# Row maxima to the shift's row: 52 of 64 transposing products replaced by two DMA hops in a two-layer cross-attention kernel

### What does this kernel compute?

```python
def _L0_xattn_ref(x, context, Wq, Wk, Wv, Wo, bo, gamma, beta):      # layer 0, head width 64
    h = _layernorm(x, gamma, beta)
    Q = (h @ Wq).reshape(B, NQ, 16, 64)
    K = (context @ Wk).reshape(B, NC, 16, 64)
    V = (context @ Wv).reshape(B, NC, 16, 64)
    attn = jnp.einsum('bihd,bjhd->bhij', Q, K)
    attn = jax.nn.softmax(attn, axis=-1) * 64 ** (-0.5)
    vals = jnp.einsum('bhij,bjhd->bihd', attn, V).reshape(B, NQ, 1024)
    return x + vals @ Wo + bo

def _L1_xattn_ref(x, encoder_out, norm_w, wq, wkv, wout):            # layer 1, head width 32
    xn = x * jax.lax.rsqrt(jnp.mean(x * x, axis=-1, keepdims=True) + 1e-5) * norm_w
    q, (k, v) = xn @ wq, split(encoder_out @ wkv)
    q, k = l2_normalized(_rotate(q)), l2_normalized(_rotate(k))
    attn = jax.nn.softmax(jnp.einsum('bqhd,bkhd->bhqk', q, k) * jnp.sqrt(32.), axis=-1)
    return x + jnp.einsum('bhqk,bkhd->bqhd', attn, v).reshape(B, 1024, 512) @ wout
```

### What does the change do?

Three things change together for 13 of the 16 half-turns of layer 0 in each batch (turns 1 to 6, and the second half of turn 0), 52 of 64 in all:

- VectorE's last reduction writes `neg_rows` (partition, head, tile) and not the spread `neg_max`; the `T` entry becomes a `rows` entry, on which only the DMA queue acts. It writes the maxima to DRAM in runs of four numbers, waits for that write, and reads the two rows of 512 numbers back into rows 0 and 64 of `shift`. The 8 products of 64 columns and ScalarE's copy are gone for them, and the scores wait for the second hop in their place.
- The four queries in a run must be neighbours. So all `R` products, of all 64 half-turns, take every fourth query as their stationary operand, where they took 128 neighbouring ones. ScalarE's copy for the `T` entries that remain undoes this order with a strided write.
- `shift` is zeroed once at the start. As the `T` entries leave the plan's list of work, the choice of the work banks for the entries beside them is made anew by the same rule.

```diff
+def by_products(t, half):
+    return TURN[t][2] == 7 or (TURN[t][2], half) == (0, 0)
+
+def shifts_loaded(t, half):
+    return sum(not by_products(i, half) for i in range(t + 1) if TURN[i][1] == 0)
...
         for i, st in enumerate(half):
+            for e in beside[i]:
+                if e.kind == "T" and not by_products(e.t, e.i):
+                    e.kind = "rows"
...
+    shift_rows = nc.dram_tensor("shift_rows_dram", (G0, S), F32, kind="Internal").ap()
...
+        neg_rows = sb("neg_rows", [P, G0, HT], F32R)
...
+            def send_shift(t, half):
+                out_no = shifts_loaded(t, 0) + shifts_loaded(t - (half == 0), 1)
+                sp.wait_ge(neg_max_ok, 2 * turn0_no(t) + half + 1)
+                with nc.allow_non_contiguous_dma("runs of four maxima"):
+                    sp.dma_start(shift_rows[:, tokens(half)].rearrange("h (p j) -> p h j", j=HT), neg_rows[:, :, :].bitcast(F32)).then_inc(shift_out, 16)
+                sp.wait_ge(shift_out, 16 * out_no)
+                sp.dma_start(shift[t % 2][0:D0 + 1:D0, tokens(half)].bitcast(F32), shift_rows[:, tokens(half)]).then_inc(shift_in[half], 16)
+
             def entry(e):
-                if e.kind == "den":
+                if e.kind == "rows":
+                    send_shift(e.t, e.i)
+                elif e.kind == "den":
...
-                    mm = pe.matmul(maxima_banks(e)[:, h, :], high[0, "q", par][r, tile(half * HT + qt)], high[0, "k", par][r, tokens(n)],
+                    mm = pe.matmul(maxima_banks(e)[:, h, :], high[0, "q", par][r, half * HALF + qt:(half + 1) * HALF:HT], high[0, "k", par][r, tokens(n)],
                                    start=True, stop=True)
...
-                        wait_freed(pe, ITEM["T", t, n])
+                        if by_products(t, n):
+                            wait_freed(pe, ITEM["T", t, n])
+                        else:
+                            pe.wait_ge(shift_in[n], 16 * shifts_loaded(t, n))
...
-                    act.activation(shift[par][:, tokens(e.i)], w, ACT.Copy).then_inc(act_freed, 1)
+                    act.activation(shift[par][:, tokens(e.i)].rearrange("r (p j) -> r j p", j=HT), w.rearrange("r (j p) -> r j p", p=P),
+                                   ACT.Copy).then_inc(act_freed, 1)
...
-                    dve.tensor_reduce(neg_max[:, :, 0:D0 + 1:D0], tile_max[:, :, :, :], AX.X, ALU.min).then_inc(neg_max_ok, 1)
+                    if by_products(e.t, half):
+                        dve.tensor_reduce(neg_max[:, :, 0:D0 + 1:D0], tile_max[:, :, :, :], AX.X, ALU.min).then_inc(neg_max_ok, 1)
+                    else:
+                        out_no = shifts_loaded(e.t, 0) + shifts_loaded(e.t - (half == 0), 1)
+                        if out_no > 1:
+                            dve.wait_ge(shift_out, 16 * (out_no - 1))
+                        dve.tensor_reduce(neg_rows[:, :, :].rearrange("p h j -> p j h"), tile_max[:, :, :, :], AX.X, ALU.min).then_inc(neg_max_ok, 1)
...
+            for i in range(2):
+                dve.memset(shift[i][:, :].bitcast(F32), 0.0)
```

More of the change, by code:

```diff
@@ L471, in build @@
         neg_max_ok = sem("neg_max_ok")
+        shift_out = sem("shift_out")
+        shift_in = [sem(f"shift_in{i}") for i in range(2)]
         scores_ok = sem("scores_ok")
```

### What does the profiler show before the change?

The page is one execution under the profiler, slowest core; times in us unless marked ns, Lnnn a source line. Parts: engine busy times, 40 slices in busy tenths (PEclk is TensorE's granted clock), DMA queues, the critical chain, the costliest instruction groups (busy, mean ns, idle before and its releaser), DMA issues.

```text
span 3297.5 us, 73037 instructions
## 1 busy us (share of the span) xinstructions
PE 3101.0 (94%) x31708; PEld 1575.8 (48%) x31708; DVE 2336.7 (71%) x2580; ACT 1396.3 (42%) x1472; POOL 485.3 (15%) x221
## 2 busy tenths in 40 slices
PE   6999999899899999989989999999999999999997
PEld 3555555454355455544345555554434455555441
DVE  3677776687776776678777777767877777776876
ACT  1333333456433333355633333335563333334564
POOL 1000002352000000335100000024410000012430
PEclk8999999999999999999999999999999999999999
DMA  3001000201111010011111110101111101000001
GB/s 110 15 25 26 21 25 16 59 21 40 45 51 28 21 25 21 22 51 27 40 45 47 28 25 21 25 15 57 24 40 59 36 21 25 25 24 19 21 16 37
DMA packets 178405, 107.28 MB, mean 33 GB/s; under 512 B 81452, under 2 KB 147116, under 8 KB 178088
## 3 DMA queue, kind: packets, MB, share of 16 engines
q1 hardware_dynamic: 178088, 102.60, 11.7%
HBM read 93.12 MB, written 9.42 MB: 31 GB/s over the span
## 4 chain that ended last, share of the span: by engine, by line
PE 84%; DVE 8%; issue 3%; ACT 2%; DMA 2%; SPq 1%; POOL 0%; DVEq 0%; ACTq 0%; POOLq 0%
PE scores L682 20%; PE o_acc L694 19%; PE work L721 12%; PE work L715 11%; PE work L759 10%; PE work L650 5%; DVE acc L853 3%; PE work L752 2%; PE work L742 2%; DVE tile_max L837 1%; ACT probs L786 1%; PE work L747 1%; PE work L769 1%; DVE stats L873 1%; DMA rows_dram<-sums 0%
## 5 line engine op out<-in xcount | busy, mean ns | idle before, releaser
L786 ACT ACTIVATE probs<-scores 128x1024 f32<-128x1024 f32 (+1 forms) x768 | 980.9, 1309 | 533.3 <-PE scores L682 524.3
L853 DVE TENSOR_TENSOR acc<-acc,probs 128x1024 f32<-128x1024 f32 (+1 forms) x576 | 932.4, 1619 | 22.6 <-DVE acc L853 0.9
L837 DVE TENSOR_REDUCE tile_max<-work 128x2 f32<-128x1024 f32 x496 | 607.1, 1224 | 476.2 <-PE work L650 473.1
L694 PE MATMUL o_acc<-probs,v_tok 128*64 128x512 f32 (+1 forms) x4096 | 777.1, 610 | 0.2 <-ACT probs L786 0.2
L968 POOL TENSOR_TENSOR inv<-sumsq,power 128x16 f32<-128x16 f32 x64 | 186.5, 2914 | 2040.8 <-DVE sumsq L916 2040.4
L759 PE MATMUL work<-wo,o_sum 128*32 128x512 f32 (+1 forms) x2072 | 404.8, 610 | 60.1 <-issue 40.4
L682 PE MATMUL scores<-q_high,k_high 32*128 32x512 f16 (+1 forms) x2048 | 310.2, 395 | 25.9 <-ACT probs L786 12.9
L938 DVE TENSOR_TENSOR resid<-work,resid 128x512 f32<-128x512 f32 x384 | 262.1, 686 | 101.2 <-PE work L759 101.0
L694 PEld LDWEIGHTS o_acc<-probs,v_tok 128*64 128x64 f32 (+1 forms) x4096 | 165.4, 122 | 347.0 <-issue 335.3
L682 PE MATMUL scores<-q_high,k_low 32*128 32x512 f16 (+1 forms) x2048 | 303.0, 385 | 0.0
L682 PE MATMUL scores<-q_low,k_high 32*128 32x512 f16 (+1 forms) x2048 | 302.0, 383 | 0.0
(11 more groups left out here) (76 smaller groups left out, 2709.8 us busy)
## 6 DMA issues: line engine op xcount, KB each, us to landing
recip<-rows_dram SPq DMA_DIRECT2D x380, 64.0 KB, 2.2
stage<-in_x_dram SPq DMA_DIRECT2D x8, 1024.0 KB, 7.1
wq<-in_L_xattn_Wq_dram SPq DMA_DIRECT2D x32, 256.0 KB, 2.7
resid<-in_x_dram SPq DMA_DIRECT2D x8, 1024.0 KB, 5.2
wo<-in_L_xattn_Wo_dram SPq DMA_DIRECT2D x32, 256.0 KB, 2.7
out_dram<-resid SPq DMA_DIRECT2D x8, 1024.0 KB, 4.3
wk<-in_L_xattn_Wk_dram SPq DMA_DIRECT2D x32, 192.0 KB, 2.5
wv<-in_L_xattn_Wv_dram SPq DMA_DIRECT2D x32, 192.0 KB, 2.5
```

Source lines behind the costliest of these rows:

```text
L694: mm = pe.matmul(o_acc[h * d:(h + 1) * d, :], v_tok[par][:, kt, h * d:(h + 1) * d], probs[:, unit_slot(t, n, kt, h // 2), h % 2, :], start ...
L786: act.activation(block_probs(t, n, kt), scores[:, 2 * (no % 2):2 * (no % 2) + g, :], ACT.Exp, scale=(1.0, float(D1) ** 0.5 / QK_SCALE ** 2 ...
L837: dve.tensor_reduce(tile_max[:, qt, :, n:n + 1], maxima_banks(e), AX.X, ALU.max, negate=True).then_inc(dve_freed, 1)
L853: dve.tensor_tensor(a, block_probs(t, n, 0) if kt == 1 else a, block_probs(t, n, kt), ALU.add).then_inc(add_ok, units)
```

### How long did it take before?

| | before |
|---|---|
| median of 3 executions | 3295.63 us (3294.53 to 3298.99) |
| the profiled execution | 3299.25 us, span 3297.5 us |
| busy PE / PE weight loads | 3101.0 us (94%) / 1575.8 us (48%) |
| busy VectorE / ScalarE / GpSimd | 2336.7 (71%) / 1396.3 (42%) / 485.3 us (15%) |
| granted TensorE clock, mean | 0.984 of full speed |
| chain that ended last | PE 84%, DVE 8%, issue 3%, ACT 2%, DMA 2%, DMA queue 1% |

### Faster or slower?

Run time stayed within half a per cent, down by 0.34%.

| | before | after |
|---|---|---|
| median | 3298.99 us (9 runs, 3294.44 to 3305.28) | 3286.51 us (9 runs, 3283.03 to 3292.91) |
| the profiled execution | 3299.25 us, span 3297.5 us | 3292.91 us, span 3291.1 us |
| granted TensorE clock, mean | 0.984 | 0.983 |
| busy PE / PE weight loads | 3101.0 / 1575.8 us | 3095.1 / 1588.1 us |

The ratio of after to before is 0.9966, 95% interval 0.9955 to 0.9977: faster by 0.34%, some 11 us of 3299. Forecast were 42 us (1.3%), and a time between 3238 and 3292 us. The direction is right and the time lies in the range, but the gain is about a quarter of the forecast one. The profiled execution of after is the slowest of its nine, so its span shows only 6 us of the 11.

A forecast was written before the change was run, and what follows sets the result against it. The prediction took TensorE to bound layer 0 (busy in 94% of the span). It summed -50 us for 52 removed entries and 8 us given back to -42 us, and predicted 3254 us, range 3238 to 3292.

The forecast's parts named there:

- The lost transposing products: TensorE, layer 0: 52 entries that turn the maxima leave, 0.97 us each start to start, 50 us less, with 8 us given back.
- 0.97 - 0.15 = 0.82 us: Layer 0: 0.97 us saved start to start for each removed entry, less an estimated 0.15 us wait given back.
- The 0.15 us: Row-maximum product behind each removed entry: estimated wait until VectorE frees its bank and signals, 8 us in all.
- the forecast 42 us: Whole kernel: -50 us for the removed entries plus 8 us for bank waits, -42 us.
- loads of twice the time would still hide: Row-maximum products: a pair's loads take about 0.19 us, its products 0.46 us, so doubled loads would cost nothing.
- The rival: Strided stationary loads in row-maximum products: four times the time exposes 0.28 us in 512 pairs, 143 us, near 3397 us; chance 0.15.
- The two DMA hops that carry the maxima hide: DMA queue: both hops land in about 5 us, while the reader stands three steps, about 20 us, behind.
- the hops send the reciprocals some 0.6 us later: DMA queue: the reciprocals go out some 0.6 us later, an estimate, and have more room than that.

### Why the direction was right and the gain about a quarter of the forecast

**The main cause.** The changed kernel multiplies each tile of queries with the keys to find the row maxima, and it loads every fourth query as the stationary operand, a stride of 16 bytes. That made each such weight load 305 ns long where it was 183. With neighbouring queries put back, and all else as changed, the kernel took 3249.9 us, ratio 0.9868 to the kernel before (0.9853 to 0.9882); as changed it has 0.9966. So the stride alone gave back 0.98 of the 1.32% that the rest of the change gains, 32 us of 43. The same stride put alone into the kernel before cost 1.00% (0.83 to 1.17), 33 us. The clock doesn't explain it: in six plain halves of layer 0 (in turns 2 to 5 of the last batch), with a granted clock of 1.00 throughout, the stride costs 0.48 us for a half in the changed kernel (31.30 against 30.82) and 0.45 us in the kernel before (32.13 against 31.68).

**The lost transposing products, forecast at 50 us less 8 us: right.** 54.4 us of busy time left TensorE, from start to start 0.97 us for each of the 52 entries. Without the stride a plain half of layer 0 fell from 31.68 to 30.82 us, by 0.86 us, where 0.97 - 0.15 = 0.82 us was forecast. The 0.15 us was the wait for an output tile's bank. After the change the row-maximum product does start behind that tile, at 185.68 us against the end of VectorE's addition at 184.93 + 0.69 = 185.62 us, and the wait costs about 0.10 us: it starts 0.96 us after the group of products ahead of it, and in the kernel before the work behind that same group starts after 0.86 us (186.56 against 185.70). In the whole kernel the forecast 42 us met 43 us measured.

**The step that failed: "loads of twice the time would still hide".** The prediction compared 0.19 us for the two loads of a pair with 0.46 us for its two products, and so took every load to run beside an earlier product and put the longer load at nothing in the sum. 300 of the 512 pairs have a load that starts together with its product, and there the 0.12 us that the load grows is 0.12 us of TensorE's time: the next product comes 0.46 us after the start of such a pair where it came after 0.34 us. In a plain half 4 of 8 pairs are of this kind, 0.48 us, which is what was measured. In the whole kernel 300 x 0.12 = 36 us is an estimate from these rows; measured were 32 us (26 to 38). The load grew by only 1.66, less than the factor 2 that was called safe.

The trace of before showed these loads already: at 187.53 us load and product are listed with the same start. No wait for VectorE held it there, as the bank had been free since 186.60 us. 286 of the 300 stand behind a product whose stationary operand has another form (most often 128 partitions by 64 columns, against 64 by 128), and in the whole trace of before no load at such a change of form starts ahead of its product. That the change of form is what holds the load back is read from the traces; no kernel was run with the order changed.

The number that it was compared with was no measure of hiding either. 0.46 us is near the mean length of one product's record (453 ns), which contains the loads that don't hide; within a stream of one form the pairs start 0.23 us apart (187.87 to 188.10). The hidden loads of 305 ns cost nothing even against that: 0.33 us to the next product behind such a pair, and 0.36 us before.

**The rival: right in kind, wrong in size and in weight.** A longer strided load was named as the strongest way to a slower kernel, at four times the time and 143 us, with a chance of 0.15 that it eats the gain. The penalty came, at 1.66 times and 32 us, too small to turn the sign. Because it was an all-or-nothing term with a small chance, and not a term of the sum, the forecast time was 32 us too low. The Trainium skill, SBUF — State Buffer, section "Door 1: The DMA port swizzle", says of the 16-byte lines that one needs "≥2 hits per line to absorb SRAM access latency". By that rule, the trace agrees: one number of each 16 bytes gives 305 ns, two give 191, four give 183. The time of a kernel with two of each 16 bytes was the same as before within 0.15%. Strides other than these three were not run.

**The two DMA hops that carry the maxima hide: right.** TensorE is never listed as waiting for the load of the shift. With neighbouring queries a plain half takes 30.82 us with the hops, and 30.83 us in a kernel without hops and waits. The forecast that the hops send the reciprocals some 0.6 us later was too small, in the one half looked at by 1 us: their write went out 1.63 us after they were made, where it was 0.03 us. It cost nothing there, as the two plain halves show. In the whole time the kernel without hops was 12 us slower, not faster, at a lower granted clock in three of its four runs (0.981 to 0.982, against 0.984 to 0.986); why is open.

**Other causes.** The granted clock had a small part at most in the measured outcome. In the profiled executions its mean is 0.984 before and 0.983 after, and the lower one sits in the slowest of the nine executions after. The clock differs from run to run of one kernel by as much: 0.983 to 0.986 over the nine.

### What carries over to other kernels?

When a change alters how an operand is read, price the load as a term of the sum: an fp32 stationary operand with one number per 16 bytes cost 1.66 times the load here, with two per 16 bytes almost nothing. Then look in the timeline whether the load is listed with the same start as its product: such a load is not hidden, whatever the average pitch says. Here that was so wherever the product ahead had a stationary operand of another form, with or without a wait. A layout chosen to help a small transfer off the critical path (runs of four for 4 KB of maxima) can be paid for on the engine that bounds the kernel.

### What was not expected of the hardware?

- ScalarE pays for the same stride on its writes. Its copy of a transposed bank into `shift` took 597 ns before and takes 1100 ns when it writes with a stride of 16 bytes. Only 12 copies are left, and ScalarE isn't the limit:

```profile
L835 ACT ACTIVATE shift<-work x12: 1079/1100/1127, 72.5 to 2967.5; 128x512 fp32r<-128x512 f32 x12
```

- TensorE's granted clock can fall from its 2.4 GHz level to 1.2 GHz behind a short idle stretch. In after, TensorE was busy for 0.46 us of the 2 us from 513 us, and the clock then fell; the eight value products that start at 515.61 us took 3.63 us, where 1.94 us is usual. The stretches (us, then busy PE, PEld, DVE, ACT, POOL, granted clock, DMA share, GB/s):

```profile
513.00:515.00 2.00, 0.46 (x4) 0.01 (x2) 2.00 (x4) 1.60 (x2) 2.00 (x1) 1.00 0.48 136
515.00:517.00 2.00, 1.94 (x6) 0.81 (x8) 1.28 (x3) 0.00 (x0) 1.92 (x3) 0.67 0.00 0
517.00:519.00 2.00, 2.00 (x6) 0.49 (x4) 2.00 (x2) 0.00 (x0) 1.45 (x1) 0.50 0.00 0
```

  In the profile of before the same place had an idle stretch of 1.71 us and no fall. The half took 35.5 to 35.7 us in all four batches of after, against 33.7 to 33.9 us in three batches of four before. But the kernel before with every second query, as fast as before within 0.15%, took 35.1 to 35.3 us there in all four batches of its profile. So the profiles, one for each kernel, don't show it as a cost of the change.
